# Fetching 8 of the left half's 16 token blocks with indirect DMAs in a one-layer language tower

## What was changed

When the left half of the result is done, ScalarE also copies it to `h2` and writes it from there to a scratch of 128 rows of 1 KB in DRAM. GpSimd then issues 8 indirect DMAs, each of which reads 128 rows by the tokens' ids, into the place of the output projection's weights (`wo`, not used after attention); one trial of an indirect DMA is issued after attention. The token ids are loaded a second time in another order and put into range by three VectorE operations. TensorE gathers only the blocks 8 to 15 of the left half, all after unit 20. SyncE stores the 8 fetched blocks with one DMA, after the first store of the right half.

```diff
--- before.py
+++ after.py
@@ -34,7 +34,7 @@
 WARM_UP = 6
 
 
-def tower_program(nc, ids, embT, cols, rows, projT, wqkvT, woT, gate_up, down, out):
+def tower_program(nc, ids, tokens, embT, cols, rows, projT, wqkvT, woT, gate_up, down, out):
     T = out.shape[0]
     DC = embT.shape[1]
     D = DC * P
@@ -110,12 +110,19 @@
         staged = [raw[:, 2 * n:2 * n + 2, :].rearrange("p s n -> p (s n)")[:, 0:TB * HW].rearrange(
             "p (j d) -> p j d", j=TB) for n in range(2)]
 
+
+        FETCHED = 8
+        fetched = wo[:, :, :].rearrange("p c o -> p (c o)")[:, 0:FETCHED * HW].rearrange("p (j d) -> p j d", j=FETCHED)
+        left_rows = nc.dram_tensor("left_rows", (P, HW), F32).ap()
+
         cols_sb = sb("cols_sb", [P, cols.shape[1]])
         gate_w = cols_sb[:, GW:GW + DC * EXPERTS].rearrange("p (c e) -> p c e", c=DC)
         rows_sb = sb("rows_sb", [P, rows.shape[1]])
         ones = sb("ones", [P, 1])
         ids_sb = sb("ids_sb", [TB, P], I32)
         ids_f = sb("ids_f", [TB, 2, P])
+        tokens_sb = sb("tokens_sb", [P, 2, TB], I32)
+        tokens_f = sb("tokens_f", [P, 2, TB])
         ids_b = sb("ids_b", [P, P], BF16)
         ident = sb("ident", [P, P])
         ident_r = sb("ident_r", [P, P], F32R)
@@ -171,11 +178,11 @@
         half_cols = [slice(0, HW), slice(HW, D)]
         acc = [ps_acc[:, 0:HW], ps_x[:, 0:HW]]
 
-        GATHERS = [(0, j, 2) for j in range(0, TB, 2)] + [(1, j, 2) for j in range(0, TB - 2, 2)] + [
+        GATHERS = [(0, j, 2) for j in range(FETCHED, TB, 2)] + [(1, j, 2) for j in range(0, TB - 2, 2)] + [
             (1, TB - 2, 1), (1, TB - 1, 1)]
         LEFT = sum(n == 0 for n, _, _ in GATHERS)
 
-        STORES = [[0, 1], [2, 3], [4, 5], [6, 7], [8, 9], [10, 11], [12, 13], [14], [15, 16]]
+        STORES = [[0, 1], [2, 3], [4, 5], [6, 7], [8, 9], [10], [11, 12]]
         assert TB == 16
 
 
@@ -217,6 +224,9 @@
         turned, turned_hi, turned_lo = sem("turned"), sem("turned_hi"), sem("turned_lo")
         row_hi_ready, row_lo_ready = sem("row_hi_ready"), sem("row_lo_ready")
         gathered, even_out, odd_out, stored = sem("gathered"), sem("even_out"), sem("odd_out"), sem("stored")
+        tokens_in, tokens_fixed, fetch_tried = sem("tokens_in"), sem("tokens_fixed"), sem("fetch_tried")
+        left_ready, left_written, fetched_in, fetched_out = (
+            sem(n) for n in ("left_ready", "left_written", "fetched_in", "fetched_out"))
 
         def split_slot_free(eng, u):
 
@@ -249,6 +259,7 @@
                 sp.dma_start(dst, wqkvT[part]).then_inc(landed, 16)
             sp.dma_start(rows_sb[:], rows.to_broadcast([P, rows.shape[1]])).then_inc(rows_in, 16)
             sp.dma_start(wo[:], woT).then_inc(wo_in, 16)
+            sp.dma_start(tokens_sb[:, 0], tokens).then_inc(tokens_in, 16)
 
             units = [gate_up.rearrange("e h p c g n -> (e h) p (c g n)")[u] for u in range(GATES)] + [
                 down[n, pair] for n in range(2) for pair in range(PAIRS)]
@@ -278,6 +289,10 @@
                 n, a, _ = GATHERS[loads[0]]
                 b = GATHERS[loads[-1]][1] + GATHERS[loads[-1]][2]
                 sp.dma_start(out_rows[:, a:b, half_cols[n]], staged[n][:, a:b, :]).then_inc(stored, 16)
+                if loads == STORES[2]:
+                    sp.wait_ge(fetched_in, 16 * FETCHED)
+                    sp.dma_start(out_rows[:, 0:FETCHED, half_cols[0]], fetched).then_inc(fetched_out, 16)
+            sp.wait_ge(fetched_out, 16)
             sp.wait_ge(stored, 16 * len(STORES))
 
 
@@ -303,6 +318,16 @@
             pool.tensor_scalar(u3, mv2[:, 1:2], LN_EPS, 1.0, ALU.add, ALU.mult).then_inc(moments2, 1)
             pool.wait_ge(moments2, 3)
             pool.tensor_tensor(k2, u3, exponent[:, 0:1], ALU.pow).then_inc(k2_ready, 1)
+
+            pool.wait_ge(tokens_fixed, 3)
+            pool.wait_ge(attended, 2)
+            pool.indirect_dma_start(fetched[:, 0, 0:TB].bitcast(I32), None, tokens,
+                                    bass.IndirectOffsetOnAxis(tokens_sb[:, 1, 0:1], 0)).then_inc(fetch_tried, 16)
+            pool.wait_ge(fetch_tried, 16)
+            pool.wait_ge(left_written, 16)
+            for j in range(FETCHED):
+                pool.indirect_dma_start(fetched[:, j, :], None, left_rows,
+                                        bass.IndirectOffsetOnAxis(tokens_sb[:, 1, j:j + 1], 0)).then_inc(fetched_in, 16)
 
 
 
@@ -411,7 +436,11 @@
             for u in range(GATES + SPLIT, UNITS):
                 if u == UNITS - 2:
                     act.wait_ge(unit_done, GATES + PAIRS)
+                    act.wait_ge(h2_lo_ready, 1)
+                    act.activation(h2[:, half_cols[0]], acc[0], ACT.Copy).then_inc(left_ready, 1)
                     act.activation(row_hi[:, half_cols[0]], acc[0], ACT.Copy).then_inc(row_hi_ready, 1)
+                    act.wait_ge(left_ready, 1)
+                    act.dma_start(left_rows, h2[:, half_cols[0]]).then_inc(left_written, 16)
                 for k in range(DC):
                     split_hi(u, k)
             for i in range(0, LEFT, 2):
@@ -637,6 +666,15 @@
                     dve.tensor_tensor(h2_lo, h2[:], h2_hi.bitcast(F32), ALU.subtract).then_inc(h2_lo_ready, 1)
                 for k in range(DC):
                     split_lo(u + 2, k)
+                if u == 4:
+                    dve.wait_ge(tokens_in, 16)
+                    dve.tensor_scalar(tokens_f[:, 0], tokens_sb[:, 0], 0.0, float(P), ALU.is_lt,
+                                      ALU.mult).then_inc(tokens_fixed, 1)
+                    dve.wait_ge(tokens_fixed, 1)
+                    dve.tensor_tensor(tokens_f[:, 1], tokens_f[:, 0], tokens_sb[:, 0], ALU.add).then_inc(tokens_fixed, 1)
+                    dve.wait_ge(tokens_fixed, 2)
+                    dve.tensor_scalar(tokens_sb[:, 1], tokens_f[:, 1], 0.0, float(P - 1), ALU.max,
+                                      ALU.min).then_inc(tokens_fixed, 1)
                 if u > 0:
                     interT_lo_of(u - 1)
             interT_lo_of(GATES - 1)
@@ -862,10 +900,7 @@
                     if u == GATES and k == 2:
                         turn_inter(GATES - 1)
                 if u == GATES + PAIRS:
-                    for i in range(GATHER_BANKS):
-                        gather(i)
-                if u == GATES + PAIRS + 1:
-                    for i in range(GATHER_BANKS, LEFT):
+                    for i in range(LEFT):
                         gather(i)
             for i in range(LEFT, len(GATHERS)):
                 gather(i)
@@ -896,6 +931,7 @@
 
     data = {
         "ids": x.reshape(P, TB).T,
+        "tokens": x.reshape(P, TB),
         "embT": chunked(emb.T),
         "cols": np.concatenate([column(a["L0_tok_norm_weight"]), column(bv), column(bq), column(bk),
                                 chunked(a["L0_ffn_gate_w"].T).reshape(P, DC * E)], axis=1),
```

## The program it belongs to

```python
h = rms_norm(rms_norm(emb_table[ids]) * norm_weight @ proj.T)     # 2048 ids out of 128 rows, 512 wide
h = h + attention(layernorm(h))                                   # one head, 2048 keys
x = layernorm(h)
for e in range(8):                                                # 8 experts, the best 2 of each token
    g, u = split(x @ w_gate_up[e].T)
    out = out + (silu(g) * u) @ w_down[e].T * comb[:, e:e + 1]
h = h + out                                                       # (1, 2048, 512) f32
```

## The kernel as it stood

| | |
|---|---|
| time, median of 3 runs | 150.02 us (149.14 to 150.58) |
| the profiled execution's own time | 148.18 us |
| its span in the profile | 146.2 us |
| mean granted TensorE clock | 0.989 |
| PE busy | 135.4 us (93%) |
| VectorE (DVE) busy | 122.9 us (84%) |
| ScalarE (ACT) busy | 101.7 us (70%) |
| GpSimd (POOL) busy | 3.5 us (2%) |
| moved by DMA | 44.76 MB, mean 306 GB/s |

### Profiler output for the unedited kernel

One profiled execution on the slowest core, in us unless ns is written; L12 is line 12 of the kernel. 1 busy time (PEld: TensorE's weight loads), 2 busy tenths in 40 slices (PEclk: granted clock), 3 DMA queues, 4 the chain that ended last, 5 costly groups with the idle time before them and its releaser, 6 DMA issues.

```text
span 146.2 us, 2604 instructions
## 1 busy us (share of the span) xinstructions
PE 135.4 (93%) x899; PEld 126.6 (87%) x899; DVE 122.9 (84%) x216; ACT 101.7 (70%) x172; POOL 3.5 (2%) x14
## 2 busy tenths in 40 slices
PE   7798999889899999999999999999999999999730
PEld 2595777669799999999999999999999999999730
DVE  2389999698999999999999999999999999900430
ACT  3238479768999599869899698886958778400440
POOL 2000200011000000000000000000000000000000
PEclk9999999999999999999999999999999999999995
DMA  3998999945688899999999989999999940294097
GB/s 67 417 430 368 405 438 427 421 200 197 234 350 336 269 336 342 317 377 324 385 407 360 324 280 397 336 367 359 290 367 405 350 206 0 91 339 148 0 310 264
DMA packets 9035, 44.76 MB, mean 306 GB/s; under 512 B 816, under 2 KB 4928, under 8 KB 5440
## 3 DMA queue, kind: packets, MB, share of 16 engines
q1 hardware_dynamic: 8736, 44.32, 80.6%
q10 hardware_dynamic: 288, 0.29, 0.9%
HBM read 40.41 MB, written 4.19 MB: 305 GB/s over the span
## 4 chain that ended last, share of the span: by engine, by line
PE 77%; DMA 11%; ACT 3%; DVE 2%; issue 2%; ACTq 1%; DVEq 0%
PE ps_gu L798 39%; PE ps_x L833 11%; PE ps_acc L833 11%; DMA raw<-gate_up 8%; PE ps_gu L848 4%; PE ps_t L809 3%; DMA raw<-embT 3%; PE ps_gu L766 2%; ACT slot_hi L320 1%; PE ps_x L690 1%; PE ps_t L848 1%; PE ps_acc L690 1%; PE ps_acc L730 1%; PE ps_t L741 1%; PE ps_gu L730 1%
## 5 line engine op out<-in xcount | busy, mean ns | idle before, releaser
L433 DVE TENSOR_TENSOR slot_lo<-raw,slot_hi 128x704 fp32r<-128x704 f32 x64 | 52.9, 876 | 0.0
L320 ACT ACTIVATE slot_hi<-raw 128x704 fp32r<-128x704 f32 x64 | 46.8, 784 | 7.3 <-DMA raw<-gate_up 7.2
L798 PE MATMUL ps_gu<-slot_hi,x1T_hi 128*128 128x352 f32 x120 | 39.9, 332 | 0.7 <-ACT slot_hi L320 0.7
L798 PE MATMUL ps_gu<-slot_lo,x1T_hi 128*128 128x352 f32 x120 | 38.8, 324 | 0.0
L798 PE MATMUL ps_gu<-slot_hi,x1T_lo 128*128 128x352 f32 x120 | 38.8, 323 | 0.0
L322 ACT ACTIVATE slot_hi<-raw 128x768 fp32r<-128x768 f32 (+1 forms) x32 | 23.0, 782 | 6.5 <-DMA raw<-down 6.4
L437 DVE TENSOR_TENSOR slot_lo<-raw,slot_hi 128x768 fp32r<-128x768 f32 (+1 forms) x32 | 26.0, 875 | 0.0
L798 PEld LDWEIGHTS ps_gu<-slot_hi,x1T_hi 128*128 128x128 f32 x120 | 22.6, 188 | 1.0 <-ACT slot_hi L320 1.0
L798 PEld LDWEIGHTS ps_gu<-slot_lo,x1T_hi 128*128 128x128 f32 x120 | 22.6, 188 | 0.0
L798 PEld LDWEIGHTS ps_gu<-slot_hi,x1T_lo 128*128 128x128 f32 x120 | 22.5, 188 | 0.0
L833 PE MATMUL ps_acc<-slot_hi,interT_hi 128*128 128x256 f32 x44 | 12.6, 286 | 0.0
(11 more groups left out here) (170 smaller groups left out, 198.4 us busy)
## 6 DMA issues: line engine op xcount, KB each, us to landing
raw<-gate_up SPq DMA_DIRECT2D x16, 1408.0 KB, 8.1
raw<-down SPq DMA_DIRECT2D x8, 1408.0 KB, 8.4
out<-raw SPq DMA_DIRECT2D x7, 512.0 KB, 4.3
raw<-wqkvT SPq DMA_DIRECT2D x3, 1024.0 KB, 9.4
raw<-projT SPq DMA_DIRECT2D x2, 512.0 KB, 4.9
wo<-woT SPq DMA_DIRECT2D x1, 1024.0 KB, 13.6
out<-raw SPq DMA_DIRECT2D x2, 256.0 KB, 4.2
rows_sb<-rows SPq DMA_DIRECT2D x1, 264.0 KB, 11.7
```

What stands on the lines that cost most here:

```text
L320: act.activation(gate_part(slot_hi, u)[:, k, :, 0:HALF], gate_raw(u, k), ACT.Copy).then_inc(hi_done, 1)
L433: dve.tensor_tensor(gate_part(slot_lo, u)[:, k, :, 0:HALF], gate_raw(u, k), gate_part(slot_hi, u)[:, k, :, 0:HALF].bitcast(F32), ALU.subtr ...
L798: ins = pe.matmul(ps_gu[:, 2 * (u % 2) + g, 0:HALF], x[:, c], w[:, c, g, 0:HALF], start=(c == 0 and n == 0), stop=(c == DC - 1 and n == 2))
```

## Expected

TensorE's chain was taken to bound the kernel until the last down product, then the DMA engines' output drain. -1.9 us and +3.1 us gave +1.2 us, plus 0.2 us for small operations: 151.5 us predicted, range 150.3 to 154.3.

## On the chip

New time over old: 1.0068, so slower.

Over 20 runs each, the changed kernel takes 149.78 us (median; 149.46 to 152.4) and the kernel before 149.16 us (148.4 to 151.44). The ratio is 1.0068, with an interval of 1.0046 to 1.009: slower by 0.7%, about 1.0 us (0.7 to 1.3). The ratio is taken from runs in the chip's faster state alone and is not the quotient of the two medians, which lie 0.6 us apart. The profiled execution took 150.03 us with a span of 148.1 us and a mean granted clock of 0.976; its window of full DMA work at the end, when TensorE is idle and the granted clock reads 0.50, is longer.

What follows compares the result with a forecast made beforehand.

Steps and rivals of the forecast that it cites:

- The gain on TensorE: Left gathers in the right half: dropping 8 blocks saves 1.9 us, so the last down product ends 1.9 us sooner.
- no split held them: VectorE's splits before the last unit: the last ends at 125.3 us, before that unit starts near 129.5 us; no delay.
- The longer drain: Output drain at the end: 1.05 MB moved behind the first right store, 3.15 MB at 340 GB/s, adding 3.1 us.
- The way out that the prediction named: Final drain: the packed buffer's store moves at 400 GB/s, 3.15 MB take 7.9 us, giving 149.8 us; no separate chance.
- The sum: Kernel's end: TensorE's 1.9 us gain and the drain's 3.1 us cost together give +1.2 us.
- The fetches in time: GpSimd's 8 fetches: 1 to 1.5 us each, ending near 132 us, before SyncE asks for them at 136.5 us.
- the terms put on top of the sum: Added machinery: the tokens' small load and three small VectorE operations add 0.2 us.
- the outcome given the best chance: Whole kernel: slower by over 1%, chance 0.53, against 0.40 for within 1% and 0.07 for faster by over 1%.

## Review

### Why the prediction was right in its mechanism and too high in its time

**The main cause.** The change makes the kernel 0.7% slower (ratio 1.0068, 1.0046 to 1.009) because it moves 1.05 MB of the left half's output out of the time in which TensorE works and behind the first store of the right half, where the DMA engines are the limit. That costs more than the 1.9 us that TensorE gains. From the end of TensorE's last down product to the end of the DMA data the kernel before takes 10.0 us and the changed one 13.2 us. With no fetch at all, only two left stores of the kernel before put behind the first right one, this tail was 13.1 us and the kernel 1.0188 times as long (1.0119 to 1.0257), 2.8 us. With the fetched store left out of the changed kernel the tail was 10.1 us again, and the kernel took 147.13 us, 0.9901 of the kernel before (0.9857 to 0.9945).

**The gain on TensorE: right.** 1.9 us were to come from 16 products fewer in TensorE's unbroken chain. (The prediction speaks of four gathers for the left half; there are eight, of two blocks each, and its 3.8 us cover all 32 products of them.) With the 8 blocks taken out of the kernel before, and nothing in their place, it took 0.9874 of its time (0.9835 to 0.9913), 1.9 us less; the last three units of weights ran back to back in 11.88 us, and no split held them. In the changed kernel's own trace the last down product came only 1.4 us sooner than in the trace of the kernel before, 134.0 against 135.4 us; 0.4 us of the difference to 1.9 us was there when the down projection began.

**The longer drain: right.** It was reckoned as 1.05 MB at 340 GB/s, 3.1 us. The tail grew by 3.2 us, at 331 to 351 GB/s in every full microsecond after the first. The drain's data started at about 137.9 us where 137.3 us was reckoned, as the last product came later. The Trainium skill, on its page "DMA: Bandwidth & Descriptors", section "Specifications", gives an HBM limit of about 358 GB/s for one core, a stack's 716 GB/s shared by two. The measured drain stays just under it, but that limit does not hold for the loads of this case: the kernel before moved 400 GB/s from 12 to 22 us. The way out that the prediction named, a packed buffer stored at 400 GB/s and a time of 149.8 us, did not occur, and that 149.78 us was measured is chance: the changed kernel's full microseconds hold the packed store as well and show none above 351 GB/s. The packed buffer still goes to rows of 1 KB in DRAM. From 138 to 147 us the trace counts 3068 packets for 3.06 MB, all of them under 2 KB; the loads from 12 to 22 us took 581 packets for 4.00 MB. That the size of the packets sets the rate is not shown, as no run changed it and the two streams differ in direction too.

**The sum.** Put together, these two give -1.9 + 3.2 = +1.3 us with the part ahead of them alike, and the ratio says +1.0 us (0.7 to 1.3). The predicted +1.2 us lies inside. The two profiled executions lie further apart, 148.18 and 150.03 us, as their traces have -1.4 + 3.2 = +1.8 us; that of the kernel before was faster than each of its 20 runs.

**The fetches in time: right that they are, but 3 us later than reckoned.** They were to end near 132 us and be wanted at 136.5 us, with the scratch written by about 120 us. The scratch of 128 KB was issued at 116.9 us and took 5.6 us to land, so the first fetch began at 123.2 us; the eight began 1.25 us apart, but for one gap of 1.7 us and one of 1.5, the last at 132.7 us. In the kernel whose fetched store was moved ahead, SyncE was released 2.8 us after the last fetch began; so in the changed kernel I estimate that the fetched rows were there at about 135.4 us (the last packets of GpSimd's queue moved at 135.1 us), 2 us before the store was issued at 137.4 us. In that place the fetches cost the end nothing. They do bar the better one: with the store moved ahead it waited for them until 135.9 us, the kernel took 1.0009 of the time of the kernel before (0.996 to 1.0058), and the tail was still 11.7 us. The same page of the Trainium skill, section "Issuing engines are not separate DMA queues", says that transfers from all issuing engines run on the same 16 DMA engines and interleave. The trace agrees: with the fetched store left out, SyncE's stores and GpSimd's fetches together filled the engines from 130 to 134 us (share 1.03, 345 GB/s), with 1.00 MB on the one's queue and 0.38 MB on the other's.

**What failed: the time that the sum was added to, and the terms put on top of the sum.** The prediction was 151.5 us, with 150.3 us as its lower end, and 149.78 us were measured, 1.7 us less. Half of this miss, 0.86 us, is the time that the prediction started from: it took 150.02 us, the median of three runs, and over 20 runs the kernel before takes 149.16 us. The other half is the change. The prediction stands 1.5 us above its start: 1.2 us from the sum, 0.2 us for the token load and the small VectorE operations, and the rest rounding. Between the two medians of 20 runs there are 0.6 us, and by the ratio 1.0 us. Nothing in the rows priced those 0.2 us, and no experiment here isolates them. All the machinery together cost about 0.4 us between the two kernels that differ by it, with intervals that also allow nothing. The range's lower end, 0.3 us above the start, left no room for either, and the outcome given the best chance, slower by over 1% (0.53), did not come; within 1% had 0.40.

**What stays open.** The start of the down projection lies between 99.6 and 100.7 us in the six traces (both kernels and the four experiments), a spread as large as the whole effect; 100.7 us is that of the kernel with only its stores reordered, which does nothing different before that point. A part of any difference of half a microsecond between two single traces is therefore of this kind. The 0.6 us by which the last down product came later with the machinery (scratch, fetches and token load, no fetched store) than without it has not been separated from this spread. What sets the drain's rate of about 340 GB/s is open too.

### What to carry to other kernels

Where the last stretch is a drain at full DMA bandwidth, count the bytes that are issued behind its start, for each change: a megabyte that had gone out under compute costs its whole transfer time (3.1 to 3.2 us of tail here) once it stands in the drain. Work taken off the compute engine is worth only its own time (1.9 us for 16 products), so it must not pay with bytes moved to the end. Take the spread of the base into the range too: the median of three runs missed that of 20 by 0.9 us, as much as the effect.

### What the runs showed of the hardware that was not expected

- A write of 128 KB to DRAM took 5.6 us from issue (116.9 us) to landing while the last weights were loading (DMA share 0.90 to 1.05 from 116 to 120 us). None of its packets moved before 119.5 us, nearly all did from 119.5 to 121.5 us, and the last 8 came by 122 us; GpSimd went on at 123.20 us, 1.2 us after them.
- An indirect DMA of 128 rows of 1 KB takes GpSimd 1.25 us in a row of them (0.95 us and 0.30 us of issue), with one of 1.43 us and one of 1.17 us in place of 0.95 near the start of the row, and lands 2.7 us after its issue at best, 4.7 us at worst.
- VectorE's splits did not slow down visibly in the trace while GpSimd issued the fetches: the last eight took 6.62 us both before and after the change, with two or three of the fetches issued beside them.
